# An attention stage with its own order for every batch, own banks for the first two fronts, the last batch shared with VectorE, and the residual loaded one stage ahead

**Trace summary.** The page is one execution under the profiler, slowest core; times in us unless marked ns, Lnnn a source line. Parts: engine busy times, 40 slices in busy tenths (PEclk is TensorE's granted clock), DMA queues, the critical chain, the costliest instruction groups (busy, mean ns, idle before and its releaser), DMA issues. The chain is left out here.

```text
span 1251.0 us, 16413 instructions
## 1 busy us (share of the span) xinstructions
PE 1090.0 (87%) x5914; PEld 923.1 (74%) x5914; DVE 730.0 (58%) x1598; ACT 528.2 (42%) x911; POOL 362.4 (29%) x328
## 2 busy tenths in 40 slices
PE   6887999999999999999999799857995658888885
PEld 5666878888788788788888687636882348888885
DVE  6545554644744744735735644136544659999993
ACT  3275333443433433423434422104435246666655
POOL 1101001211301301301300300209003628878985
PEclk9999899999999999999999899988997868889897
DMA  8000000010010010100200100001101320001002
GB/s 255 23 12 1 18 1 1 17 34 0 17 34 0 17 34 0 38 12 0 67 0 0 34 1 17 17 18 68 34 1 67 102 100 2 1 1 35 18 17 68
DMA packets 34681, 36.88 MB, mean 29 GB/s; under 512 B 1309, under 2 KB 29002, under 8 KB 34634
## 3 DMA queue, kind: packets, MB, share of 16 engines
q1 hardware_dynamic: 34512, 36.25, 9.0%
q10 hardware_dynamic: 90, 0.02, 0.0%
q0 software_dynamic: 32, 0.00, 0.0%
HBM read 27.88 MB, written 8.39 MB: 29 GB/s over the span
## 5 line engine op out<-in xcount | busy, mean ns | idle before, releaser
L787 ACT ACTIVATE gate<-PS,cols 128x256 f32<-128x256 f32 (+2 forms) x312 | 155.8, 566 | 208.0 <-PE PS L94 196.8
L1728 PE MATMUL PS<-wh,v 128*128 128x129 f32 x1024 | 137.1, 299 | 14.6 <-DVE xr L1647 11.5
L1728 PEld LDWEIGHTS PS<-wh,v 128*128 128x128 f32 x1024 | 134.1, 215 | 16.0 <-ACT v L1487 13.4
L1571 POOL TENSOR_TENSOR v<-v,PENT 128x1024 f32<-128x1024 f32 x64 | 135.2, 2135 | 19.6 <-DVE v L1630 19.6
L92 PE MATMUL PS<-XSh,WIh 128*128 128x256 f32 (+2 forms) x312 | 116.8, 374 | 16.9 <-DVE XSl L832 7.5
L92 PE MATMUL PS<-ATh,N0h 128*128 128x512 f32 x320 | 127.2, 398 | 0.0
L93 PE MATMUL PS<-ATl,N0h 128*128 128x512 f32 x320 | 125.3, 392 | 0.0
L94 PE MATMUL PS<-ATh,N0l 128*128 128x512 f32 x320 | 125.0, 391 | 0.0
L842 DVE TENSOR_TENSOR IG<-gate 128x256 f32<-128x256 f32 (+2 forms) x48 | 24.0, 499 | 172.5 <-ACT gate L787 172.5
L590 POOL TENSOR_SCALAR VE<-MV 128x8 f32<-128x8 f32 x16 | 6.2, 385 | 389.9 <-DVE MV L532 389.9
L92 PE MATMUL PS<-ATh,N1h 128*128 128x512 f32 x256 | 106.5, 416 | 12.5 <-DVE N1l L869 12.5
(11 more groups left out here) (251 smaller groups left out, 2373.9 us busy)
## 6 DMA issues: line engine op xcount, KB each, us to landing
NAT<-in_adj_dram SPq DMA_DIRECT2D x8, 512.0 KB, 7.8
XL<-in_x_dram SPq DMA_DIRECT2D x8, 512.0 KB, 4.0
XN<-in_x_dram SPq DMA_DIRECT2D x8, 512.0 KB, 3.6
x_dram<-Z SPq DMA_DIRECT2D x8, 512.0 KB, 3.0
XA<-x_dram SPq DMA_DIRECT2D x8, 512.0 KB, 3.2
out_dram<-xo SPq DMA_DIRECT2D x8, 512.0 KB, 3.2
XL<-x_dram SPq DMA_DIRECT2D x4, 512.0 KB, 3.3
XL<-in_adj_dram SPq DMA_DIRECT2D x4, 512.0 KB, 3.2
```

The costliest lines, as they stand in the source:

```text
L787: nc.scalar.activation(gates[g][:, 0:n], PS[:, g, 0:n], ACT.Tanh if g == GATE_G else ACT.Sigmoid, bias=col(C_LSTM + 4 * (p - 1) + g)).then ...
L1571: nc.gpsimd.tensor_tensor(V[j][:, :], V[j][:, :], PENT[:, j, :], ALU.add).then_inc(m_ok.sem, 1)
L1728: mm = nc.tensor.matmul(att(t), V[j][:, t * P:(t + 1) * P], WH[b % NW][:, j, :], start=(j == 0 and t % 3 == 0), stop=(j == NT - 1), skip_g ...
```

**Starting point.**

- median of 3 runs: 1253.66 us (1252.39 to 1253.67)
- the profiled execution's own time: 1253.13 us
- its span in the profile: 1251.0 us
- busy share PE, DVE, ACT, POOL: 87%, 58%, 42%, 29%
- mean granted clock of TensorE: 0.939 of full speed
- attention stage, first residual load to the end: 993.2 to 1251.0 us
- one residual load of 512 KB, issue to landing: 3.2 us

**Task.**

```
B, N, D = 8, 1024, 128
# layer 2, end
out = batchnorm(relu(batchnorm(agg @ W1.T + b1, g1, be1)) @ W2.T + b2, g2, be2)
x = layernorm(x + out)                                  # "front" of the attention stage
# layer 3
Wh = x @ W                                              # [B, N, D]
s1, s2 = Wh @ a1, Wh @ a2
e = s1[:, :, None] + s2[:, None, :]
e = where(e >= 0, e, 0.2 * e)
e = where(adj == 0, -inf, e)
x = layernorm(x + softmax(e, -1) @ Wh)
```

**Patch.** The residual `XA` (8 batches, 4 MB) is placed where one of the adjacency tiles was and is loaded during the second half of layer 2, each load behind one of the adjacency; `V` takes the place of the other tile. The second batch norm's parameters are made inside the attention block, and the Exp table is loaded at the end of ScalarE's part in layer 2. The loop over `i` is replaced, on every engine, by a written list of steps, in which the distance between the batches differs from step to step. The fronts of batches 0 and 1 use four banks that nothing else uses yet, and batch 0's spread of `s2` goes to `PB`. VectorE takes the second half of batch 0's front scale and features, three of eight masks of the last batch, and half of its last scale; its output leaves in two halves.

```diff
+        XA = nc.alloc_sbuf_tensor_at("XA", [P, B, NT, D], F32, offset=ath_at)
+        VT = nc.alloc_sbuf_tensor_at("VT", [P, NT, T], F32, offset=atl_at)
...
                     sp.dma_start(NAT2[n % 2][:, :], adj[n * P:(n + 1) * P, :]).then_inc(nat_in[n % 2], 16)
+                    if n >= 2:
+                        xa_in.reach(sp, n - 3)
+                        sp.dma_start(flat(XA[:, n - 2]), x1_dram[n - 2]).then_inc(xa_in.sem, 16)
+                for b in range(NT - 2, B):
+                    xa_in.reach(sp, b - 1)
+                    sp.dma_start(flat(XA[:, b]), x1_dram[b]).then_inc(xa_in.sem, 16)
...
                         nc.scalar.activation(v, v, ACT.Relu, bias=bnp[:, c, 4:5], scale=bnp[:, c, 3:4]).then_inc(relu_ok.sem, 1)
+                nc.scalar.preload_act_table(ACT.Exp)
...
-        with nc.Block() as block:
-            batch_norm_params(block, [(2, flat(S2[:, :, :]), C_G2, C_BE2)], 10, 2)
...
+        FRONT_BANKS = [(PB, PB + 1), (0, 1)] + [(PF, PF)] * (B - 2)
+        LAST = B - 1
+        LAST_ON_DVE = (3, 5, 7)
...
                 for b in range(B):
-                    sp.dma_start(flat(XA[:, b]), x1_dram[b]).then_inc(xa_in.sem, 16)
-                    xa_in.reach(sp, b)
...
             @block.scalar
-                for i in range(-8, B):
-                    out_scale(i, 0)
...
-                    normal(i + 8)
-                    slopes(i + 5, 1)
+                normal(0, 0)
+                normal(0, 1)
+                normal(1)
+                normal(2)
+                normal(3)
+                normal(4)
+                front_scale(0, 0)
+                normal(5)
+                features(0, 0)
+                front_scale(1, 0)
+                row_terms(0)
+                features_taken(0)
...
             @block.gpsimd
+                mask(6, 7)
+                mask(7, 0)
+                out_power(4)
+                mask(7, 1)
+                mask(7, 2)
+                mask(7, 4)
+                out_power(5)
+                mask(7, 6)
+                out_power(6)
+                out_power(7)
             @block.vector
+                batch_norm_dve(dve, BN2, 10, 2)
...
+                def front_scale(b, h):
+                    fshift.reach(dve, b)
+                    for t in range(4 * h, 4 * h + 4):
+                        ins = nc.vector.tensor_scalar(XA[:, b, t, :], XA[:, b, t, :], RS3[:, FRONT, b % 2, t:t + 1],
+                                                      SH3[:, FRONT, b % 2, t:t + 1], ALU.mult, ALU.add)
+                    ins.then_inc(x3_dve, 1)
+
+                def features(b, h):
+                    x3t_pe.reach(dve, b, h + 1)
+                    nc.vector.tensor_copy(F3[b % 2][:, halves[h]], PS[:, FRONT_BANKS[b][h], :]).then_inc(f_dve, 1)
+
+                def mask(b, j):
+                    v_ok.reach(dve, b, j + 1)
+                    nc.vector.tensor_tensor(V[j], V[j], PENT[:, j, :], ALU.add).then_inc(m_dve, 1)
...
-                for i in range(-5, B):
-                    maximum(i + 2, 0)
-                    added(i + 4, 1)
-                    maximum(i + 2, 1)
-                    score(i + 1, 2)
...
+                added(0, 0)
+                added(0, 1)
+                added(1, 0)
+                added(1, 1)
+                added(2, 0)
+                front_stats(0)
+                added(2, 1)
+                front_stats(1)
+                added(3, 0)
+                front_scale(0, 1)
+                added(3, 1)
+                added(4, 0)
+                features(0, 1)
+                front_stats(2)
+                front_stats(3)
+                added(4, 1)
+                maximum(0, 0)
+                maximum(0, 1)
...
+                maximum(0, 7)
+                front_stats(4)
+                maximum(1, 0)
+                added(5, 0)
+                score(0, 0)
+                score(0, 1)
+                added(5, 1)
...
+                out_stats(4)
+                score(7, 0)
+                out_stats(5)
+                score(7, 1)
+                totals(6)
+                mixed(6)
+                score(7, 2)
+                score(7, 3)
+                score(7, 4)
+                mask(7, 3)
+                score(7, 5)
+                score(7, 6)
+                mask(7, 5)
+                score(7, 7)
+                mask(7, 7)
+                out_stats(6)
+                totals(7)
+                mixed(7)
+                out_stats(7)
+                out_scale(7, 1)
             @block.tensor
+                back(0, 0)
+                back(0, 1)
+                back(1, 0)
+                back(1, 1)
+                back(2, 0)
+                back(2, 1, free=(y_ok, 2, 1))
+                back(3, 0, free=(y_ok, 2, 2))
...
+                forth(0, 0)
+                back(4, 0, free=(y_ok, 3, 2))
+                forth(0, 1)
+                linear(0, 0, free=(y_ok, 4, 1))
+                linear(0, 1)
+                spread_s2(0)
```

More of the change, by code:

```diff
@@ L1262, in _ @@
             def _(dve):
[L1263 to L1276, removed]
+                batch_norm_dve(dve, BN1, 0, 0)
@@ L1435, in _ @@
                     out_ok.reach(sp, b)
+                for h in range(2):
+                    if h == 0:
+                        res_ok.reach(sp, LAST, 1)
+                    else:
+                        sp.wait_ge(res_dve, 1)
+                    sp.dma_start(out[LAST, h * HALF:(h + 1) * HALF].rearrange("(t p) d -> p t d", p=P),
+                                 XO[LAST % 2][:, 4 * h:4 * h + 4, :]).then_inc(out_ok.sem, 16)
+                out_ok.reach(sp, B)
             @block.scalar
@@ L1495, in out_scale @@
+                    nc.scalar.activation(SUM2[:, b % 2, :], SUM[:, b % 2, :], ACT.Square, scale=math.sqrt(LN_EPS)).then_inc(sum2_ok.sem, 1)
                 def out_scale(b, h):
[L1496 to L1502, removed]
@@ new lines, in _ @@
+                exponential(0, 7)
+                slopes(2, 0)
+                features(3, 0)
+                slopes(2, 1)
+                front_scale(4, 1)
+                features(3, 1)
+                exponential(1, 0)
+                taken(3)
+                exponential(1, 1)
+                exponential(1, 2)
+                exponential(1, 3)
+                slopes(3, 0)
+                exponential(1, 4)
+                features(4, 0)
+                exponential(1, 5)
+                features(4, 1)
@@ new lines, in _ @@
+                features(5, 1)
+                squares(1)
+                exponential(2, 7)
+                front_scale(6, 0)
+                exponential(3, 0)
+                slopes(4, 0)
+                exponential(3, 1)
+                taken(5)
+                exponential(3, 2)
+                out_scale(0, 0)
+                squares(2)
+                slopes(4, 1)
+                front_scale(6, 1)
+                exponential(3, 3)
+                exponential(3, 4)
+                slopes(5, 0)
@@ new lines, in _ @@
+                exponential(4, 3)
+                exponential(4, 4)
+                exponential(4, 5)
+                features(7, 0)
+                exponential(4, 6)
+                squares(3)
+                exponential(4, 7)
+                features(7, 1)
+                exponential(5, 0)
+                slopes(6, 1)
+                out_scale(2, 0)
+                exponential(5, 1)
+                taken(7)
+                squares(4)
+                exponential(5, 2)
+                exponential(5, 3)
@@ new lines, in _ @@
+                front_power(1)
+                front_power(2)
+                rows(0)
+                front_power(3)
+                front_power(4)
+                mask(0, 0)
+                mask(0, 1)
+                mask(0, 2)
+                mask(0, 3)
+                mask(0, 4)
+                rows(1)
+                mask(0, 5)
+                mask(0, 6)
+                mask(0, 7)
+                mask(1, 0)
+                mask(1, 1)
+                front_power(5)
+                mask(1, 2)
@@ new lines, in _ @@
+                mask(1, 3)
+                rows(2)
+                mask(1, 4)
+                mask(1, 5)
+                mask(1, 6)
+                mask(1, 7)
+                mask(2, 0)
+                mask(2, 1)
+                mask(2, 2)
+                mask(2, 3)
+                mask(2, 4)
+                rows(3)
+                out_power(0)
+                mask(2, 5)
+                mask(2, 6)
+                mask(2, 7)
+                front_power(6)
+                mask(3, 0)
@@ new lines, in _ @@
+                mask(3, 1)
+                mask(3, 2)
+                out_power(1)
+                rows(4)
+                mask(3, 3)
+                mask(3, 4)
+                mask(3, 5)
+                front_power(7)
+                mask(3, 6)
+                mask(3, 7)
+                mask(4, 0)
+                mask(4, 1)
+                mask(4, 2)
+                mask(4, 3)
```

(323 more changed lines are left out.)

525 lines of the change are left out of this document (279 added, 246 removed).

**After the run.** Faster: a run takes 1.5% less time than it did.

| | before | after |
|---|---|---|
| median | 1253.57 us (4 runs) | 1234.45 us (4 runs, 1232.70 to 1235.43) |
| ratio to before | | 0.9848, 95% interval 0.9831 to 0.9865 |
| the profiled execution's own time | 1253.13 us | 1234.45 us |
| its span | 1251.0 us | 1232.6 us |
| busy us DVE, PE, POOL | 730.0, 1090.0, 362.4 | 736.3, 1081.4, 357.8 |

The kernel is 19.1 us faster. The forecast was 1241 us; the measured time lies near the lower end of its range.

The account below looks back on a forecast made before the run. VectorE was taken to set the attention stage's pace, so it could only start fuller and end sooner. 12.5 - 1.5 - 2 + 2.3 + 1.6, about 13 us, gave 1241 us, between 1233 and 1250 us.

Parts of the forecast that it names:

- VectorE bounds the middle: Attention stage: VectorE is busy 39.52 of 40 us from 1060 us, 39.93 from 1140 us; no order shortens that stretch.
- The start: Up to the first score: first maximum about 2 us earlier, about 8 us moved into idle time, 2.64 us wait closed.
- The slower end of layer 2: Loading the residual beside the adjacency puts two 3.2 us transfers behind each GpSimd pass of 3.63 us; charged 2 us.
- Extra work on VectorE: VectorE gets a half scale and a copy, charged 1.5 us.
- The last batch: GpSimd keeps five of eight masks, 10.5 us; TensorE's eight sums of 1.79 us, 14.3, bind instead: 2.3 us less.
- The shared last scale: At the end, sharing the last scale of 3.18 us gives 1.6 us.

**Why the prediction was right, and where it was not.**

**The main cause.** VectorE paces the attention stage, and its work from the stage's start to `mixed(6)`, the step that takes up batch 6's sums, is nearly the same in both kernels, 202.5 and 202.0 us. What fell is its idle time in that stretch, from 27.3 to 7.4 us. With the loop kept and the structure changed (early load, banks, table, block) that idle time was still 22.8 us, 10.7 of it in one piece, and the kernel only 0.24% faster; with just 4.5 us of statistics moved out of the idle time the new kernel lost 5.0 us. So the written order, which does the fronts of batches 2 to 4 before the first maximum, makes most of the gain, and it needs the extra banks for it: with all fronts in one bank the new kernel took 1245.70 us. VectorE's share of batch 0's front (a half scale and a copy) came with the order in every run that had it; what the order gives without that share is not shown.

**VectorE bounds the middle:** right. After the change too it is busy 39.8 of 40 us from 1060 us on and 39.9 of 40 from 1140 us on.

**The start, forecast at 12.5 us:** the mechanism was right, the sizes were a little off. The forecast had the first maximum 2 us earlier, 8 us of work moved ahead of it and the wait of 2.6 us before the first score closed, and charged the late start of the stage and VectorE's extra work apart. Counted from the start of the stage the first maximum came 2.6 us sooner (0.7 us in absolute time, 1016.40 against 1017.07 us), with 9.0 us more work before it (18.1 against 9.1 us, 1.8 of it the extra work), and the wait closed. Idle time up to the first score fell by 14.3 us. Of this the banks of batches 0 and 1 are decisive: without them the new kernel took 1245.70 us, 11.3 us more by the medians and 9.2 by the ratios to the kernel before. The forecast named the banks and the residual in one breath; with the residual loaded late the kernel took 1233.18 us, as fast as with it. One thing the forecast did not look at: the kernel before ran batch 0's and batch 1's multiplications by the weights at a granted clock near 0.5, and the second of them, 3.80 us long, stood ahead of the transposes for the first score. The new kernel did it at 1.00, in 2.05 us, and earlier. How much of the closed wait of 2.6 us is order and how much clock was not tried.

**The slower end of layer 2, forecast at 2 us:** the size was right, 1.95 us; with the residual loaded later the stage began 2.1 us earlier. The path was in part another than the slipping of GpSimd's passes that the forecast charged. They slipped 1.7 us, about the 1.9 us by which they had ended ahead of the stage. VectorE's last statistics ended 0.9 us later, and the block another 1.0 us after that, since the sync engine had its last two loads to issue, until 992.15 us. The timeline of that engine (SPq):

```profile
984.37 0.33 SPq L1326 DMA_DIRECT2D XA<-x_dram  x1
988.54 3.61 SPq L1329 DMA_DIRECT2D XA<-x_dram  x2
```

**Extra work on VectorE, forecast at 1.5 us:** the half scale (1.11 us) and the copy (0.69 us) are there, but two scores of the last batch now come after `mixed(6)`, so the work before it did not grow: it fell by 0.5 us.

**The last batch, forecast 2.3 us shorter:** this is the step that failed. It became 1.6 us longer. The forecast counted GpSimd's five masks as 10.5 us and let TensorE's eight sums of 1.79 us bind. But ahead of GpSimd's last mask stood the power of batch 5, and beside each of VectorE's masks an operation of GpSimd took 0.7 to 0.9 us longer. With the power behind that mask the last batch took 16.4 us and the kernel 1232.44 us; TensorE then worked through, and its eight sums took 16.2 us. The 1.79 us a sum is TensorE's rate at a granted clock of 1.00, and the forecast took it for the whole batch. In both kernels TensorE idles 2.6 us ahead of these sums, and its clock is at 0.50 for a part of them (from 1204 to 1206 us in the new one). The baseline was off too: the last batch of the kernel before already ran within 0.3 us of TensorE (16.17 of 16.44 us busy), since GpSimd masked it in part while the sums of batch 6 still ran. Its 16.77 us of masks were never the length of the last batch. In the new order sharing them does help: with all eight masks on GpSimd the last batch took 20.6 us instead of 18.0.

**The shared last scale, forecast at 1.6 us:** right. The tail is 1.5 us shorter.

**What the sum left out:** 5.6 us. That no order shortens the stretch where VectorE is full held for the middle 80 us read, not for the whole way: from the first score to `mixed(6)` VectorE idled 7.3 us before and 1.7 after. Most of it lay in the last 40 us of that way, where 4.8 us of idle became 1.2. With the loop kept and the structure changed, 4.6 us of the 7.3 stayed, at nearly the granted clock of the new kernel (0.91 and 0.92; 0.89 before). So 2.9 of the 5.6 us came only with the written order, and 2.7 were gone without it, for a cause that stays open. Which steps of the order close the rest was not tried.

Together: 14.3 + 5.6 + 0.5 (less work) - 1.95 - 1.6 + 1.5 is 18.4 us, the difference of the two spans. The forecast's terms add up to 12.9 us. It is 5.5 us short: 5.6 left out, 1.8 too little at the start and 2.0 too much charged for the extra work, against 3.9 too much hoped for in the last batch. That the time lies inside the forecast's range (1233 to 1250 us) is partly luck: had the last batch also become 2.3 us shorter, it would have been near 1230.5 us, an estimate from these terms, and below that range.

**What to carry to other kernels.**

Where one engine is full in the steady state, write down its idle time at the fill, the drain and the last few iterations, and ask which of its later work could be ready by then; that idle time, not the time of the first main operation, is what an order can win. A loop with fixed distances between iterations may hardly use free banks or early data at the fill: try structure and order together, since here the structure (banks, early data) without the order gave 3 us, the order without the extra banks 9 us, and all together 19. For the last iteration lay out every engine's queue in order, with the small operations of other iterations between, before taking one engine's rate as its length.

**What the runs showed of the hardware.**

- GpSimd and VectorE slow each other in some pairs. VectorE's mask reads two SBUF tensors; beside it a GpSimd mask took 3.05 us instead of 2.13, a power 2.59 instead of 1.67, an addition on 128x8 elements 1.20 instead of 0.20: 0.7 to 1.0 us for each mask of 1.22 us. In the new kernel VectorE's mask had 1.05, 1.07 and 0.84 us left to run when the GpSimd operation beside it began, and that operation took 0.92, 0.92 and 0.71 us longer. One of VectorE's masks took 1.86 us beside a GpSimd mask that had begun before it. Scores on VectorE, which read one operand from PSUM, left GpSimd's masks at 2.13 us. The Trainium skill, "GPSIMD Engine Reference", section "Key points", says that GpSimd shares its SBUF interfaces with VectorE and contends with instructions that have two SBUF inputs. The trace agrees, with 3.05 us for the mask instead of 2.13.
- Two streams of 512 KB loads on one queue moved 254 to 261 GB/s (windows of 10 us) where one moved 122 to 142, and a residual load took 4.1 us to land instead of 3.2. The one stream was paced by its consumer, GpSimd's pass of 3.63 us.
- Four transposes took 1.09 us at a granted clock of 0.50 (at 1029.7 us in the new kernel) and 0.63 us at 1.00 (at 1014.8 us). Sixteen matmuls of a sum took 1.80 us at 1.00.
